# Set-up block of a two-layer adaLN kernel: w0 chunks issued and checked between the modulation steps

## The diff under test

Chunks 0 to 2 are issued ahead of pieces 3 to 5 of wmod, and chunks 3 to 8 between and behind them. ScalarE rounds chunks 0 to 2 ahead of the features, 3 and 4 ahead of the projection's copy, 5 and 6 behind the log, and 7 and 8 behind the first decays. VectorE's checks 0 to 7 stand between the modulation steps, and only check 8 behind the last columns. The broadcast of B and C (`part("proj")` of SyncE) is issued behind all chunks.

```diff
@@ sync
-                for j in range(3, 6):
-                    wmod(j)
                 for j in range(3):
                     weights(j)
+                wmod(3)
+                weights(3)
+                wmod(4)
+                weights(4)
+                weights(5)
+                wmod(5)
+                weights(6)
                 for t, s in ((front.cs, "cs"), (mask, "mask"), (front.b12, "b12")):
                     sp.dma_start(t[:], io[s]).then_inc(late_in.sem, 16)
                 store(0)
+                weights(7)
+                weights(8)
                 sp.wait_ge(rows_ps, 6)
                 part("proj", 0, 0)
-                for j in range(3, 6):
-                    weights(j)
                 store(1)
-                for j in range(6, W0N):
-                    weights(j)
                 sp.wait_ge(stored, 16 * 6)
@@ scalar
+                def rounding(j): ...       # moved up, unchanged
...
                     act.activation(diagD[:, k], ident[:], ACT.Copy, scale=Dv(k)).then_inc(a_ready.sem, 1)
+                for j in range(3):
+                    rounding(j)
                 part("features", 0, 0)
+                rounding(3)
+                rounding(4)
                 part("proj", 0, 0)
...
                 part("log", 0, 0)
-                for j in range(6):
+                for j in range(5, 7):
                     rounding(j)
...
-                for j in range(6, W0N):
+                for j in range(7, W0N):
                     rounding(j)
@@ vector
                 dve.tensor_tensor(a1, a1, a0, ALU.mult).then_inc(vec_ready.sem, 1)
+                for j in range(3):
+                    check(j)
                 modulation(1)
+                check(3)
                 modulation(2)
                 by_feature(0)
+                check(4)
                 part("log", 0, 0)
                 dve.wait_ge(ln_ready.sem, 1)
                 part("dt", 0, 0)
-                for j in range(3, 6):
-                    modulation(j)
+                modulation(3)
+                check(5)
+                modulation(4)
+                check(6)
+                modulation(5)
+                check(7)
                 by_feature(1)
-                for j in range(W0N):
-                    check(j)
+                check(8)
                 dve.wait_ge(compared, W0N)
```

More of the change, by code:

```diff
@@ L992, in _, with rounding @@
                 act.sem_inc(kept.sem, kept.ahead)
+                def rounding(j):
+                    act.wait_ge(raw_in[j % 3], 16 * (j // 3 + 1))
+                    act.copy(w0[:, w0_cols(j)], raw[:, j % 3, 0:w0_len(j)]).then_inc(rounded, 1)
                 act.wait_ge(c_in, 32)
@@ L1008, in _ @@
                 part("log", 0, 0)
-                def rounding(j):
-                    act.wait_ge(raw_in[j % 3], 16 * (j // 3 + 1))
-                    act.copy(w0[:, w0_cols(j)], raw[:, j % 3, 0:w0_len(j)]).then_inc(rounded, 1)
-                for j in range(6):
+                for j in range(5, 7):
                     rounding(j)
```

## The program it belongs to

```python
def reference(x, ..., Wg, Wu, Wd, ag, au, ad, c, wmod, ...):
    mod = (silu(c) @ wmod).reshape(8, 6, 1, -1)       # once for each layer
    sa, ca, ga, sb, cb, gb = (mod[:, i] for i in range(6))
    ga = (2 * (ga >= 0) - 1) * maximum(abs(ga), 0.25)  # gb likewise
    h = layernorm(x) * (1 + ca) + sa
    x = x + ga * selective_scan(h, A_log, D, x_proj_w, dt_proj_w, dt_proj_b)
    h = layernorm(x) * (1 + cb) + sb
    x = x + gb * (((silu(h @ Wg.T * ag) * (h @ Wu.T * au)) @ Wd.T) * ad)
    # layer 1: the same frame around 32-head causal attention and a SwiGLU with w12, w3
    return x
```

## Baseline

| | |
|---|---|
| Median time | 1574.08 us (1573.63 to 1578.89, 3 runs) |
| The profiled execution | 1578.56 us; its span 1576.8 us |
| TensorE (PE) busy | 1337.9 us, 85% |
| VectorE (DVE) busy | 1113.7 us, 71% |
| ScalarE (ACT) busy | 750.1 us, 48% |
| GpSimd (POOL) busy | 216.9 us, 14% |
| HBM read and written | 113.61 and 25.69 MB |

### Its profile

One profiled execution on the slowest core, in us unless ns is written; L12 is line 12 of the kernel. 1 busy time (PEld: TensorE's weight loads), 2 busy tenths in 40 slices (PEclk: granted clock), 3 DMA queues, 4 the chain that ended last, 5 costly groups with the idle time before them and its releaser, 6 DMA issues. The chain is left out here.

```text
span 1576.8 us, 23773 instructions
## 1 busy us (share of the span) xinstructions
PE 1337.9 (85%) x9154; PEld 999.6 (63%) x9154; DVE 1113.7 (71%) x1035; ACT 750.1 (48%) x1548; POOL 216.9 (14%) x230
## 2 busy tenths in 40 slices
PE   7616689898988979898989778999999999999886
PEld 1215476676666757676767456767686767677665
DVE  1679999999999999999965555545554546464432
ACT  2467474757566465755342233433434343434242
POOL 0000100101010000100031011313131323222112
PEclk9858899999999999999999789999999999999898
DMA  7651111112112111211312724171616161515110
GB/s 287 232 194 54 67 75 68 35 54 100 54 67 88 67 36 76 75 54 54 101 54 87 176 89 109 56 135 62 134 50 140 53 133 62 134 35 137 21 41 20
DMA packets 61592, 140.63 MB, mean 89 GB/s; under 512 B 14240, under 2 KB 31904, under 8 KB 53344
## 3 DMA queue, kind: packets, MB, share of 16 engines
q1 hardware_dynamic: 61536, 139.86, 29.5%
HBM read 113.61 MB, written 25.69 MB: 88 GB/s over the span
## 5 line engine op out<-in xcount | busy, mean ns | idle before, releaser
L754 DVE TENSOR_TENSOR_SCAN l_early<-l_early 128x2048 f32<-128x2048 f32 x64 | 282.8, 4419 | 11.5 <-ACT l_early L608 9.4
L806 PE MATMUL pv<-l_early,fr_ident 128*128 128x256 f32 x1024 | 244.2, 394 | 31.4 <-DVE l_early L763 31.4
L806 PEld LDWEIGHTS pv<-l_early,fr_ident 128*128 128x128 f32 x1024 | 200.5, 198 | 77.3 <-DVE l_early L763 36.5
L822 PE MATMUL gu<-l_h2h,w 128*128 128x256 f32 (+1 forms) x704 | 198.0, 316 | 42.0 <-DVE l_hh L780 21.8
L608 ACT ACTIVATE l_early<-l_early,l_A 128x255 f32<-128x255 f32 x512 | 210.6, 500 | 38.6 <-DVE l_early L740 32.1
L822 PE MATMUL gu<-l_h2l,w 128*128 128x256 f32 (+1 forms) x704 | 182.6, 295 | 0.0
L822 PEld LDWEIGHTS gu<-l_h2h,w 128*128 128x128 f32 (+1 forms) x704 | 140.5, 200 | 56.8 <-DVE l_hh L780 26.7
L832 PE MATMUL op<-w,l_hh 128*128 128x512 f32 (+1 forms) x352 | 167.6, 605 | 8.5 <-DVE l_hh L780 8.5
L1500 DVE TENSOR_REDUCE l_nm<-l_bank 128x6 f32<-128x768 f32 x128 | 117.9, 953 | 71.8 <-PE l_bank L1594 71.2
L763 DVE TENSOR_TENSOR l_early<-l_early,shared 128x2048 f32<-128x2048 f32 x64 | 146.0, 2282 | 0.0
L726 DVE TENSOR_TENSOR l_early<-l_early,shared 128x2048 f32<-128x2048 f32 x64 | 145.4, 2271 | 0.0
(11 more groups left out here) (191 smaller groups left out, 2634.5 us busy)
## 6 DMA issues: line engine op xcount, KB each, us to landing
shared<-s_bc SPq DMA_DIRECT2D x32, 1024.0 KB, 6.0
fr_late<-s_qk SPq DMA_DIRECT2D x192, 128.0 KB, 4.5
shared<-in_wmod SPq DMA_DIRECT2D x4, 2048.0 KB, 10.1
l_early<-in_w SPq DMA_DIRECT2D x8, 1024.0 KB, 6.0
s_qk<-shared SPq DMA_DIRECT2D x32, 256.0 KB, 2.2
s_qk<-fr_rpl SPq DMA_DIRECT2D x32, 256.0 KB, 2.4
shared<-in_w SPq DMA_DIRECT2D x14, 512.0 KB, 4.5
shared<-s_rows SPq DMA_DIRECT2D x24, 256.0 KB, 4.6
```

The source lines that it names most:

```text
L754: dve.tensor_tensor_scan(ws, dA[:, i % DR].rearrange("p n t -> p (n t)"), ws, 0.0, ALU.mult, ALU.add).then_inc(scanned.sem, 1)
L806: ins = pe.matmul(ys[:, k], ident[:], w[:, s, n], start=False, stop=(h == HALF - 1 and k % 2 == 1 and n == NH - 1), skip_group_check=True)
L822: ins = pe.matmul(gu[0:r, s, g, :], wk, hk, start=(k == 0 and part_ is h2h), stop=last)
```

## A guess before measuring

The prediction took a serial tail of w0 work in the set-up block as the bound: 26.6 - 0.5 - 5 - 2, about 19 us gained, for 1555.5 us, with a range of 1551 to 1562.

## Timing with the edit

The kernel now needs 0.96% less time.

The changed kernel takes 1560.92 us (median of 5 runs, 1558.03 to 1565.58) against 1574.27 us for the kernel before (5 runs, 1573.63 to 1578.89): a ratio of 0.9904, 95% interval 0.9885 to 0.9922, which is 12 to 18 us. In 13 further runs, made beside the experiments, the kernel before had a median of 1576.56 us. The two profiled executions are not typical ones: 1578.56 us for before, 4 us above its median, and 1558.03 us, the lowest of five, for the changed kernel. So their spans (1576.8 and 1556.2 us) differ by 20.6 us, more than the medians do.

A forecast was written before the change was run, and what follows sets the result against it.

The forecast's parts named there:

- the sum: Set-up block before the main loop: 26.6 - 0.5 - 5 - 2, about 19 us gained.
- the chunk ahead of the copy: ScalarE in set-up: chunk 4's rounding ahead of the projection's copy delays TensorE's pieces 3 to 5 by 5 us.
- steps priced at 2 us and at nothing: VectorE checks in set-up: one ahead of the last modulation step, 2 us; those ahead of modulation 1 and 2, nothing.
- The tail: VectorE behind the modulation's columns: 26.6 us of w0 checks and waits become 0.5 us, one short check.
- The longer way to the columns: Set-up chain up to the modulation's columns: lengthened by 5 us for TensorE's pieces and 2 us for one check.
- The route of that delay: Set-up: the delay behind chunk 4's rounding and the projection's copy acts through TensorE's pieces 3 to 5, 5 us.
- The check ahead of the last modulation step: VectorE in set-up: one check, part of it hidden, delays the last modulation step by 2 us.
- Nothing for the checks ahead of modulation 1 and 2: VectorE in set-up: the checks ahead of these two modulation steps cost nothing more.
- The broadcast lands in time: End of set-up: the broadcast of B and C comes later than before but lands by its need; no cost.
- The way to no gain: Set-up: shared in-order waits line up, TensorE at lower clock; columns 26 us later, 1575 us; within 0.5% given 0.03.
- The loop behind it was taken as unchanged: Main loop behind set-up: unchanged, so it takes the gain of about 19 us whole.

## Looking back

### Why the prediction was right, and where its terms were off

**The cause.** The main cause of the gain is that the tail of w0 work behind the last columns of the modulation is gone. From the start of these columns to the end of the checks it took 27.3 us before and 0.9 us after; against that stand columns that come 8.6 us later. The difference, 17.8 us, is how much earlier the first scan starts (85.24 against 103.01 us), and it lies in the measured interval of the gain, 12 to 18 us around 13.4 us by the medians. The predicted 1555.5 us with a range of 1551 to 1562 was 5.4 us below the measured 1560.92 us, near the range's upper end. By the first scan the sum was close, about 19 us against 17.8, but part of that is luck: as told below, the chunk ahead of the copy, priced at 5 us, gives back only 2.6 us when it is moved away, and most of the delay comes from steps priced at 2 us and at nothing.

**The tail: 26.6 us, of which 0.5 us would remain.** Right: without the copy of the columns itself, as the prediction counts it, the tail is 26.6 us before (72.59 to 99.21 us) and 0.5 us after (80.94 to 81.44 us). The prediction took it as nine checks with waits between them, and two runs show that both halves have to be taken away. With each check of the kernel before cut to 32 columns the tail, with the copy, was still 21.8 us: chunks 3 to 8 were requested, landed and rounded one behind another, with the first decays in between. With the last three full checks of the changed kernel put back behind the columns it took 1572.05 us, 11.1 us more by the medians and 8.8 us more against the runs of before beside each. Its first scan started 10.8 us later, since three checks cost 6.6 us there and 1.1 us between the steps, and VectorE then waited 4.94 us for the broadcast behind the last chunk. Checks that VectorE makes early free the slots early: chunk 3 was requested at 29.64 us, right behind the first check, instead of 74.92 us, and the transfers ran at 412 to 416 GB/s from 30 to 50 us.

**The longer way to the columns: 7 us predicted, 8.6 us measured.** The prediction put chunk 4's rounding ahead of the projection's copy at a delay of 5 us. That copy ran 6.7 us later (47.35 against 40.68 us). The landing of chunk 4 was put near 44 us; with a rounding of 1.9 us behind it the copy would have run at 45.9 us, which is about the 5 us. The chunk landed at 45.5 us, 1.5 us later, although the transfers ran faster than the 378 GB/s that the prediction used; why was not settled. ScalarE took its instructions in order: the copy's input had been ready since 40.8 us. The Trainium skill, "TensorE: Matmul & The Clock Gate", section "Architectural detail: the array is 16× 32×32, not 1× 128×128", calls the queues of ScalarE and VectorE strict FIFO, and this trace agrees, with 6.7 us lost to it.

**The route of that delay was named wrongly.** The prediction let it act through the start of TensorE's pieces 3 to 5. They did start 7.4 us late (52.63 against 45.25 us), but with the copy put ahead of the rounding they started 4.2 us earlier and the first scan only 1.1 us. In the changed kernel the delay acts through ScalarE's softplus, behind the same rounding, on VectorE's log step, which came at 58.09 instead of 50.82 us. From there the parts add up: 7.3 us later at the log step; 0.8 us more from there to the end of the last modulation step (19.1 us instead of 18.3 us), though two full checks were put in it, since they fill what had been waits for TensorE; and 0.5 us more for the transposes and the wait for them (3.3 instead of 2.8 us). That is 8.6 us. With the rounding and check of chunk 4 moved behind the softplus and log, the log step was back at 51.36 us and the kernel took 1557.57 us. The first scan came 2.6 us earlier, not 6.7 us: VectorE waited 1.84 us for TensorE behind the log step, and the moved check took 2.2 us there. So of the 8.6 us only 2.6 us came back with the chunk moved; the other 6.0 us stayed with the softplus in its old place. By the trace they are the work that the checks add to VectorE beyond the waits that they fill, and TensorE's later start; they were not taken apart further.

**The check ahead of the last modulation step: 2 us predicted, 0.9 us measured.** TensorE's last piece ended at 71.98 us and the step began at 72.91 us, behind the check. With this check and the two other full ones put back behind the columns, the columns came 1.1 us earlier.

**Nothing for the checks ahead of modulation 1 and 2.** Wrong by itself, though without effect on the end in the changed kernel: modulation 1 began at 34.63 instead of 30.84 us, behind check 2, and modulation 2 ended 3.4 us later (46.52 against 43.11 us), behind check 3, which had waited for its chunk. The transposes that need modulation 2 stood behind the projection, which was later still (TensorE took it up at 47.76 us). Where the copy ran early again they did wait for modulation 2: with chunk 4 moved behind the log TensorE waited 3.19 us for it and began piece 3 at 48.84 us, 3.6 us later than in the kernel before.

**The broadcast lands in time.** Right: it was requested at 73.49 us, and VectorE's first product started at 81.52 us right behind the reduction.

**The way to no gain.** The columns 26 us later did not happen: TensorE was granted a mean of 0.65 of its clock from 40 to 50 us and 0.67 in the next ten, a mix of its two levels, but 1.00, the higher level, from 60 to 70 us. The prediction put the lower clock down to an idle TensorE, from a row of the kernel before with 0.66. In that row TensorE is busy for 9.39 of 10 us; after the change it is busy for 3.02 us of the same window, at nearly the same clock. So these rows do not show idleness as the reason.

**The loop behind it was taken as unchanged, to take the gain whole.** By the traces it is unchanged to within a few us: from the first to the last scan the six profiled kernels took 691.2 to 695.5 us, and behind it 778.2 to 780.5 us. The medians' 13.4 us and the 17.8 us at the first scan are not the same number; the median of the 13 further runs of before, 1576.56 us, gives 15.6 us. By the medians this gap, 4.4 us, is most of the 5.4 us by which the forecast was too low. How much of it is scatter of the runs and how much a real loss in the loop was not settled.

### What to carry to other kernels

A serial tail of load, conversion and check can be won back if its steps go where their engines wait for others, less what they add to the way there (26.4 us won and 8.6 us added here). It needs both at once: steps that free the buffers early and requests that use them early. Ahead of each step moved into the path of an in-order engine, write down when its input lands plus its own duration, and follow every chain that hangs on that engine, not only the nearest consumer; here one rounding of 1.9 us, placed ahead of a copy, made the copy 6.7 us later and, through the softplus, the log step 7.3 us later. Then look at what binds next: with the log step 6.7 us earlier again the main loop began only 2.6 us earlier. Steps placed where the engine had idle time cost 1.1 us for three checks of 2.29 us.

### What the runs showed of the hardware

The stretch from the first to the last scan varies by 4.3 us between the profiled kernels, which share this loop, through short waits for TensorE, though VectorE bounds it (busy for 677.2 of 691.2 us after the change). VectorE waited 4.4 us in eight pieces for TensorE's down projection (`op`, L832) in the trace of before, at a mean granted clock of 0.94 there, and not at all in the trace after, at 0.96. These are the waits of VectorE (us in total, times, longest) in the loop, before and after:

```profile
DVE l_early L754 <- ACT l_early L608: 9.4, 7, 1.9
DVE l_hh L780 <- PE op L832: 4.4, 8, 0.8
DVE l_early L754 <- PEq L331: 1.4, 1, 1.4
```

```profile
DVE l_early L754 <- ACT l_early L608: 9.4, 7, 1.9
DVE l_early L754 <- PEq L331: 1.4, 1, 1.4
```

Over the six profiled kernels these waits on L832 were 0, 0, 1.1, 3.3, 4.4 and 4.4 us, and the stretch took 691.2, 691.3, 692.3, 694.4, 695.5 and 695.5 us, at mean granted clocks of 0.96, 0.95, 0.95, 0.95, 0.94 and 0.94. The lengths differ by just these waits; the clock goes with them roughly. So the 20.6 us between the two profiled spans are 17.8 us up to the first scan, 4.3 us from these waits, and 1.5 us lost behind the last scan. Whether the waits have to do with the change is not shown, with one trace for each kernel: the two kernels with the old order had 4.4 us each and the four with the new order 0 to 3.3 us. The length of the set-up block alone does not decide it: the kernel with short checks and the one with checks put back began the loop at 96.1 and 96.0 us and had 4.4 and 0 us.

The eight loads of 1 MB took 13.4 us from request to landing at the median after the change, against 6.0 us before it. The change did not make the transfers slow: before it, the three loads that stood behind pieces of 2 MB took 12.7 us as well. These are the loads issued from 29 to 56 us before, and from 29 to 50 us after:

```profile
l_early<-in_w SPq DMA_DIRECT2D x3, 1024.0 KB, 12.7
```

```profile
l_early<-in_w SPq DMA_DIRECT2D x4, 1024.0 KB, 13.4
```

Chunk 4 was such a load, requested from 32.1 us on and landed at 45.5 us.
